# Second phase of a four-layer kernel: sums and turns at other places, and four exponentials ahead of the copy of the heads

## The edit

Places of uses and of VectorE's pieces are changed, and ScalarE's order within half a go. On VectorE the order changes in three spots: `stats` comes behind the products of pair 2, and the first sum of pair 2 ahead of the row maximum of place 4; the second sum of pair 3 comes ahead of the row maximum of place 16; the second sum of pair 1 ahead of the weights of pair 3. The other pieces keep their order. On ScalarE the fourth exponential of a half go now precedes `pair_att`, the copy of the heads, and the use at place 2i + 3 precedes both of the second copies (`move`) instead of standing between them.

```diff
-    USES = {0: "xnT", 1: "v0", 2: "back2", 4: "v1", 5: "v2", 6: "v3", 7: "q0", 9: "k1", 10: "q1", 11: "q2", 13:
-            "back3", 16: "k0", 18: "y0", 19: "y1", 20: "y2", 21: "out", 22: "back0", 24: "back1", 29: "q3", 30:
-            "k3", 31: "k2"}
-    PIECES = {1: ["stats"], 2: ["prodA2", "prodB2"], 4: ["first_sum2", "xn"], 6: ["take_v0", "beats", "count1",
-              "count2"], 8: ["count3", "count4", "take_v1"], 10: ["pick"], 11: ["second_sum2"], 13: ["prodA3",
-              "prodB3", "first_sum3"], 16: ["second_sum3"], 18: ["weights0"], 19: ["weights1"], 23: ["add_out",
-              "prodA0", "prodB0"], 25: ["second_sum0", "prodA1"], 26: ["prodB1"], 27: ["weights2"], 28:
-              ["first_sum1"], 29: ["weights3"], 31: ["second_sum1"]}
+    USES = {0: "xnT", 1: "v0", 2: "back2", 4: "v1", 5: "v2", 6: "v3", 7: "q0", 10: "k1", 11: "q1", 12: "q2", 13:
+            "back3", 16: "k0", 17: "y0", 18: "y1", 19: "y2", 20: "out", 22: "back0", 26: "back1", 29: "q3", 30:
+            "k2", 31: "k3"}
+    PIECES = {2: ["prodA2", "prodB2", "stats"], 3: ["first_sum2"], 4: ["xn"], 6: ["take_v0", "beats", "count1",
+              "count2"], 8: ["count3", "count4", "take_v1"], 9: ["pick", "second_sum2"], 13: ["prodA3", "prodB3",
+              "first_sum3"], 14: ["second_sum3"], 18: ["weights0", "weights1"], 23: ["add_out", "prodA0",
+              "prodB0"], 25: ["second_sum0"], 26: ["prodA1"], 27: ["prodB1", "weights2"], 28: ["first_sum1"], 31:
+              ["second_sum1", "weights3"]}
...
                         exp_ahead(i, 1)
                         exp_ahead(i + 1, 0)
+                        exp_ahead(i + 1, 1)
                         if i == T - 2 and not (kind == "first" and p == 0):
                             pair_att(g - 1, (p - 1) % PAIRS, read_by(b, p, kind))
-                        exp_ahead(i + 1, 1)
+                        small(2 * i + 3)
                         move(i + 1, 0)
-                        small(2 * i + 3)
                         move(i + 1, 1)
```

## The program it belongs to

```python
q = (x @ Wq).reshape(b, t, h, dh).transpose(0, 2, 1, 3)      # h = 8 heads of dh = 64
k = (x @ Wk).reshape(b, t, h, dh).transpose(0, 2, 1, 3)
wv = _topk_mask(gl_v, SEL) * jax.nn.sigmoid(gl_v)            # gl_v = x @ Ws: 5 experts, the best 2
xv = jnp.einsum('btd,edk->btek', x, Wv)
v = jnp.einsum('bthe,btek->bhtk', wv, xv)
probs = jax.nn.softmax(jnp.einsum('bhid,bhjd->bhij', q * scale, k), axis=-1)
attn = jnp.einsum('bhij,bhjd->bihd', probs, v)
mask_o = _topk_mask(gl_o, SEL)                               # gl_o = x @ Wd
out = jnp.einsum('bthe,bthk,ekd->btd', mask_o, attn, Wo)
```

## The kernel as it stood

| What | Value |
|---|---|
| median of 3 runs | 2268.56 us |
| profiled execution, its own time | 2266.79 us |
| its span in the profile | 2265.0 us |
| TensorE busy over the span | 2019.8 us (89%) |
| VectorE busy | 1804.1 us (80%) |
| ScalarE busy | 1467.3 us (65%) |
| row maximum of two score banks, line 1004 | mean 1220 ns, 256 times |
| exponential, line 772 | mean 698 ns, 512 times |
| copy of turned probabilities, line 783 | mean 612 ns, 512 times |

### Its profile

The page is one execution under the profiler, slowest core; times in us unless marked ns, Lnnn a source line. Parts: engine busy times, 40 slices in busy tenths (PEclk is TensorE's granted clock), DMA queues, the critical chain, the costliest instruction groups (busy, mean ns, idle before and its releaser), DMA issues. The chain is left out here.

```text
span 2265.0 us, 50493 instructions
## 1 busy us (share of the span) xinstructions
PE 2019.8 (89%) x16753; PEld 1051.9 (46%) x16753; DVE 1804.1 (80%) x3160; ACT 1467.3 (65%) x3202; POOL 1193.6 (53%) x1306
## 2 busy tenths in 40 slices
PE   6999977999999999999999999848888888888865
PEld 3666652444444444444444444424444444444343
DVE  6788764788988888988888988678887888888344
ACT  5777643776776776776776777526776776777631
POOL 5455424666668766668766667024554554545400
PEclk9999995999999999999999999958999999999987
DMA  3000000000000000000000000021111212121075
GB/s 84 2 2 2 2 17 0 1 1 0 0 0 0 0 0 0 0 0 0 0 0 0 0 0 1 1 58 55 59 55 51 65 48 57 51 64 50 3 246 173
DMA packets 69608, 65.01 MB, mean 29 GB/s; under 512 B 9153, under 2 KB 59938, under 8 KB 69410
## 3 DMA queue, kind: packets, MB, share of 16 engines
q1 hardware_dynamic: 68498, 61.70, 9.0%
q10 hardware_dynamic: 912, 0.79, 0.1%
HBM read 44.90 MB, written 17.56 MB: 28 GB/s over the span
## 5 line engine op out<-in xcount | busy, mean ns | idle before, releaser
L1754 DVE TENSOR_REDUCE c_nmax<-banks 128x2 f32<-128x1024 f32 (+3 forms) x512 | 403.0, 818 | 96.1 <-PE banks L1628 90.9
L736 POOL TENSOR_TENSOR b_vprod<-b_xvg,b_wv 128x1280 f32<-128x1280 f32 x124 | 320.4, 2604 | 275.4 <-DVE b_wv L1033 271.8
L772 ACT ACTIVATE b_prob<-banks,b_nmax 128x512 f32<-128x512 f32 x512 | 350.7, 698 | 40.5 <-DVE b_nmax L1004 40.5
L1442 POOL TENSOR_SCALAR_AFFINE_SELECT c_ex<-c_ex 128x256 f32<-128x256 f32 x512 | 202.8, 408 | 318.0 <-ACT c_ex L1516 214.0
L1004 DVE TENSOR_REDUCE b_nmax<-banks 128x2 f32<-128x1024 f32 x256 | 307.3, 1220 | 70.1 <-PE banks L891 53.8
L1516 ACT ACTIVATE c_ex<-banks 128x512 f32<-128x512 f32 x512 | 277.6, 594 | 94.4 <-PE banks L1643 91.2
L783 ACT ACTIVATE b_probT<-banks 128x512 f32<-128x512 f32 x512 | 289.3, 612 | 74.2 <-PE banks L901 74.2
L901 PEld LDWEIGHTS banks<-ident,b_prob 128*128 128x128 f32 x2048 | 227.1, 142 | 164.3 <-ACT b_probT L783 86.6
L891 PE MATMUL banks<-b_k,b_q 64*128 64x512 f32 x1024 | 273.9, 639 | 15.2 <-ACT b_prob L772 12.2
L901 PE MATMUL banks<-ident,b_prob 128*128 128x128 f32 x2048 | 276.6, 278 | 3.4 <-ACT b_probT L783 3.4
L912 PE MATMUL banks<-b_probT,b_v 128*64 128x512 f32 x1024 | 275.5, 617 | 0.0
(11 more groups left out here) (259 smaller groups left out, 3561.4 us busy)
## 6 DMA issues: line engine op xcount, KB each, us to landing
d_w<-in_L_ffn_w SPq DMA_DIRECT2D x16, 1024.0 KB, 15.2
c_stack<-c_parts SPq DMA_DIRECT2D x186, 64.0 KB, 2.0
c_k<-c_stack SPq DMA_DIRECT2D x124, 96.0 KB
c_q<-c_stack SPq DMA_DIRECT2D x64, 96.0 KB
x<-in_L_attn_x SPq DMA_DIRECT2D x16, 256.0 KB, 2.9
out<-x SPq DMA_DIRECT2D x16, 256.0 KB, 3.7
d_b<-in_L_ffn_w SPq DMA_DIRECT2D x8, 256.0 KB
c_q<-c_shifts SPq DMA_DIRECT2D x64, 12.0 KB
```

The costliest lines, as they stand in the source:

```text
L736: own.ran(nc.gpsimd.tensor_tensor(vprod[:, heads], xvg[:, i, 0:VC].rearrange("p (a e k) -> p a e k", a=1, e=E).to_broadcast([P, H // 2, E, ...
L772: nc.scalar.activation(prob[:, par, hh, i, :], PS[:, 2 * (i % 2) + hh, :], ACT.Exp, bias=nmax[:, par, i, hh:hh + 1], accum_out=den[:, h + ...
L1442: ins = nc.gpsimd.affine_select(out=blocks[:, :, at, :], in_=blocks[:, :, at, :], compare_op=ALU.is_ge, fill=0.0, base=0, pattern=[[0, 2], ...
L1754: last = nc.vector.tensor_reduce(nmax[:, hf, t, hh:hh + 2], PS[:, buf:buf + 2, c0:c0 + (t + 1) * P], AX.X, ALU.max, negate=True)
```

## Measured

Run time went down by 1.1%.

The kernel with the change takes 2243.55 us, median of 4 runs (2239.7 to 2245.48), against 2268.56 us before (2268.51 to 2269.84): a ratio of 0.9886 with a 95% interval of 0.9869 to 0.9903, so 25.0 us less. That is faster than the range given. The profiled execution took 2239.7 us with a span of 2237.9 us.

What follows compares the result with a forecast made beforehand. The prediction took TensorE to bound the second phase, with at most 26.6 us idle to give back. Its terms, -7.7 - 4.5 + 2 = -10.2 us, gave 2258.5 us, range 2249 to 2270.

Steps and rivals of the forecast that it cites:

- its sign: Whole kernel: faster by over 0.2% at chance 0.66, within 0.2% at 0.20, slower by over 0.2% at 0.14.
- the exponentials ahead of the copied heads: ScalarE, second phase: score matmuls wait less for an exponential, 7.7 us in last goes of batches plus 4.5 us in others.
- two late row maxima: VectorE: two row maxima now come 2 us later, behind sums; 2 us taken off the gain.
- TensorE sets the pace: Second phase: TensorE busy 1038.38 of 1065.00 us, so the change can give back at most 26.6 us idle, or add.
- The wait of the turned sums stays: TensorE's turn of finished sums waits for VectorE, 9.3 us in 13 times; expected about unchanged, taken as 0.
- The rival to the other side: Maximum behind the last sum 2.5 us later, TensorE waits about 1 us per batch: about 2276 us; slower by over 0.2%: 0.14.

Runs made afterwards that it cites:

- the heads' copy: Only the copy of the heads moved behind the fourth exponential, all places and the use at 2i + 3 as in the kernel before: 2267.58 us, ratio 1.0001.

## Review

### Why the prediction was right in its sign and wrong in its cause and size

**The main cause is the place of the layer norm's statistics, which the prediction did not price at all.** Moved alone behind the two products of pair 2, they made the kernel 19.2 us faster (2248.76 against 2267.92 us); put back in the whole change, they left 2.9 us of it (2265.04 us). The time was forecast as 2258.5 us, in a range of 2249 to 2270, and is 2243.55 us.

Two terms of the forecast's sum failed. It put 12.2 us of gain on ScalarE's new order, the exponentials ahead of the copied heads; that order alone measured nothing (2267.19 against 2267.82 us). And of VectorE's new order it priced only two late row maxima, as a loss of 2 us; the statistics, put at nothing, gave 19.2 us. That the sign came out was luck: the cause named for it gave nothing by itself.

How it works, in the timelines of a batch. All small results pass through one PSUM bank, MISC, and the products of pair 2 (line 1061) release it for the projection v1 (line 926) on TensorE. Before, VectorE did the statistics first. VectorE's rows, then TensorE's scores and v1:

```profile
1000.37 2.89 DVE L1061 TENSOR_TENSOR b_yprod<-banks,b_w 128x1280 f32<-128x1280 f32 x2
...
1018.33 1.49 DVE L1077 TENSOR_TENSOR b_y<-b_y,b_yprod 128x1280 f32<-128x1280 f32 x1
1020.73 2.36 DVE L1004 TENSOR_REDUCE b_nmax<-banks 128x2 f32<-128x1024 f32 x2 [0.91 <-PE banks L891]
1023.17 2.89 DVE L1061 TENSOR_TENSOR b_yprod<-banks,b_w 128x1280 f32<-128x1280 f32 x2
1025.98 2.25 DVE L1072 TENSOR_TENSOR b_y<-b_y,b_yprod 128x1280 f32<-128x1280 f32 x1
```

```profile
1001.30 2.09 PE L891 MATMUL banks<-b_k,b_q 64*128 64x512 f32 x8
1003.33 0.94 PE L926 MATMUL banks<-b_wvg,b_xnT 128*128 128x400 f32 x2
```

v1 starts 0.07 us after the products end (1000.37 + 2.89 = 1003.26). And 17 us later VectorE ran dry for 0.91 us, waiting for TensorE's scores. With the statistics behind the products alone, VectorE and then TensorE:

```profile
854.36 2.89 DVE L1061 TENSOR_TENSOR b_yprod<-banks,b_w 128x1280 f32<-128x1280 f32 x2 [0.63 <-PE banks L935]
857.16 0.86 DVE L53 BATCH_NORM_STATS2 b_stats<-x 128x6 f32 x4
...
873.86 1.48 DVE L1077 TENSOR_TENSOR b_y<-b_y,b_yprod 128x1280 f32<-128x1280 f32 x1
875.69 2.36 DVE L1004 TENSOR_REDUCE b_nmax<-banks 128x2 f32<-128x1024 f32 x2 [0.35 <-PE banks L891]
878.13 2.89 DVE L1061 TENSOR_TENSOR b_yprod<-banks,b_w 128x1280 f32<-128x1280 f32 x2
880.94 1.59 DVE L1072 TENSOR_TENSOR b_y<-b_y,b_yprod 128x1280 f32<-128x1280 f32 x1
```

```profile
856.28 2.08 PE L891 MATMUL banks<-b_k,b_q 64*128 64x512 f32 x8
858.29 0.94 PE L926 MATMUL banks<-b_wvg,b_xnT 128*128 128x400 f32 x2
```

The products end at 857.25 us, and v1 follows the scores in front of it at 858.29 us without waiting for them. Yet that release by itself gave TensorE almost nothing: v1 starts 2.01 us after those scores start, and before it was 2.03 us. It only bounds what TensorE may gain ahead of it: with ScalarE's new order alone TensorE came 0.48 us sooner, and waited 0.42 us at v1 for the products.

What moved is VectorE's idle time. The 0.91 us behind the gates (the weights of the value experts, with which GpSimd starts) became 0.63 us ahead of the products, where VectorE now waits for the turned heads, and 0.35 us behind the gates. So TensorE's scores come 0.6 us sooner after VectorE's gates than before. (Counted from the last output, the scores are 0.8 us sooner and the gates 0.2 us.) TensorE gains its part at an earlier group of scores, which no longer waits for an exponential. VectorE's row and TensorE's, before and with the statistics moved alone:

```profile
985.66 1.73 DVE L1051 TENSOR_TENSOR b_w<-b_mo,b_rden 128x40 f32<-128x40 f32 x1
...
994.34 1.13 PE L891 MATMUL banks<-b_k,b_q 64*128 64x512 f32 x4 [0.65 <-ACT b_prob L772]
```

```profile
841.57 0.68 DVE L1051 TENSOR_TENSOR b_w<-b_mo,b_rden 128x40 f32<-128x40 f32 x1
...
848.34 2.11 PE L891 MATMUL banks<-b_k,b_q 64*128 64x512 f32 x8
```

The row maxima behind that small product come 0.8 to 0.9 us sooner, counted from the last output, as it takes 0.68 us beside GpSimd's operations instead of 1.73. Which of these shifts came first is not shown, as each engine's rhythm here rests on the others'. An estimate from the rows before: the turned heads (line 935, 998.69 + 0.65) are there at 999.3 us. Products started then end at 1002.2, and statistics behind them at 1003.7 instead of 1003.2. The gates and GpSimd would start 0.5 us later while TensorE's scores stay, which is nearly the whole 0.6 us.

**Why 0.6 us there is worth 1.5 us a batch: a step.** The first sum of pair 3 (line 1072) follows those scores, their row maxima and the products of pair 3 on VectorE, and competes with GpSimd's sums. GpSimd's timeline before, and with the statistics moved alone:

```profile
1024.38 1.28 POOL L742 TENSOR_TENSOR b_vsum<-b_vprod 128x512 f32<-128x512 f32 x1
1025.61 1.27 POOL L743 TENSOR_TENSOR b_vsum<-b_vprod 128x512 f32<-128x512 f32 x1
1026.96 2.39 POOL L745 TENSOR_TENSOR b_vsum<-b_vsum 128x512 f32<-128x512 f32 x1
```

```profile
879.90 1.28 POOL L742 TENSOR_TENSOR b_vsum<-b_vprod 128x512 f32<-128x512 f32 x1
881.14 2.52 POOL L743 TENSOR_TENSOR b_vsum<-b_vprod 128x512 f32<-128x512 f32 x1
```

Before, the sum was asked for at 1025.98 us, when the operation of line 743 had begun at 1025.61; it took 2.25 us instead of 1.48, ended 1.35 us after that operation, and the next one of GpSimd took 2.39 instead of 1.27 us. With the statistics moved alone it is asked for during line 742 and runs before line 743, and that one takes 2.52 us. The Trainium skill, page "SBUF — State Buffer", section "Who interferes with whom", says that a VectorE instruction with two SBUF inputs and a GpSimd instruction that reads SBUF exclude each other for the whole instruction. The traces agree: in these rows one of the pair takes its 1.3 to 1.5 us and the other about that much more, or what was left of that.

Cutting each batch at the start of VectorE's second sum of pair 2, just behind the gates that start GpSimd, and at the end of the first sum of pair 3 shows the step (us, from the rows' starts and lengths of one steady batch each; "asked" is the first sum's start after the cut; "projections" are k1, q1 and q2 one place later, "last sum and turns" the second sum of pair 3 and the uses y0 to `out` moved ahead):

| Kernel | output added to cut | asked | cut to end of sum | to next output | batch |
|---|---|---|---|---|---|
| before | 44.46 | 7.67 | 9.91 | 13.62 | 67.99 |
| ScalarE's order alone | 44.46 | 7.37 | 9.90 | 13.63 | 67.99 |
| projections alone | 44.46 | 7.62 | 9.90 | 13.62 | 67.98 |
| last sum and turns alone | 45.86 | 7.64 | 9.89 | 12.25 | 68.00 |
| change without statistics | 45.60 | 7.44 | 9.89 | 12.25 | 67.74 |
| statistics alone | 44.22 | 7.08 | 8.67 | 13.61 | 66.50 |
| change without sum and turns | 43.83 | 6.94 | 8.67 | 13.61 | 66.11 |
| change without ScalarE's order | 45.20 | 7.19 | 8.67 | 12.55 | 66.42 |
| change without projections | 44.96 | 6.94 | 8.66 | 12.25 | 65.87 |
| the whole change | 44.98 | 6.94 | 8.67 | 12.24 | 65.89 |

The middle stretch has two values only, 9.9 and 8.67 us, and which one it is depends on whether the sum is asked for before or after about 7.3 us, where GpSimd begins the operation of line 743 (1025.61 - 1018.33 = 7.28 in the batch before, and 7.27 or 7.28 in all the others). All kernels with the statistics moved are on the good side, all others on the bad one. This 1.23 us is most of the 1.5 us of the moved statistics; the rest is in the first stretch. What was read is where the sum falls among GpSimd's operations; no run that changed GpSimd's own work was made.

Point by point:

- **"TensorE sets the pace, so the change can give back at most its idle 26.6 us."** This step failed first. TensorE's busy time itself fell by about 14 us with no matmul taken out, as stalls hide in groups of matmuls. By the rows, the batch hangs on a loop of VectorE, TensorE and ScalarE in which each waits for the others, and in which GpSimd's operations set one stretch. The Trainium skill, page "Perfetto Trace Analysis", section "Identifying the Most-Contended Engine", says that a busy share of matmuls is no good measure of how near TensorE is to its peak rate. The trace agrees, with those 14 us, though for another reason: the page names matmuls that look smaller than they are, and here stalls made groups look longer.
- **"The exponential ahead of the copied heads gives 7.7 + 4.5 us."** Alone ScalarE's new order gave nothing (2267.19 against 2267.82 us, ratio 1.0000). The scores did start 0.48 us sooner, as forecast, and TensorE then stood 0.42 us at v1 for the products that the statistics held back. A group of scores behind v1, 1.99 us long instead of 2.26, still brought the sum of pair 3 0.3 us sooner, but it met the same GpSimd operation, at 7.37 us after the cut. The time came back as TensorE's wait for the sums, 14.0 us instead of 7.4 us in ten batches. With the statistics moved alone, ScalarE's order untouched, TensorE's list of waits over the same stretch (566 to 1244 us) is empty. Once the step is taken the order does pay: 66.4 us a batch without it in the change, 65.9 us with it, 4.4 us in all (2247.96 to 2243.55 us). A wait was priced at its length though it was not what set the length of a batch.
- **"The wait of the turned sums stays, 0 us."** Right as a size: alone the sum and its turns made the kernel 0.17% slower, and without them the whole change takes 2244.85 us. The reason was only part of it. The last stretch gets 1.37 us shorter, since a row maximum leaves it, and the first gets 1.40 us longer: TensorE comes to the heads of the next pair 0.9 us later (VectorE waits 1.65 us there instead of 0.75), and a sum behind it takes 0.5 us more beside GpSimd.
- **"Two maxima come 2 us later, take off 2 us."** No run shows such a cost. The two sums of VectorE that move entered the forecast only through these maxima, and the statistics, whose move the change names, not at all: what they stood in front of, the products and the gates that start GpSimd, was left out.
- The rival to the other side, 2276 us, said that the late maximum behind the last sum costs TensorE about 1 us in every batch. The sum and its turns alone did lose, 2271.83 us, but not so: the steady batch stayed at 68.0 us, and the last three batches of the phase took 3.6 us more.

### What to carry to other kernels

Where engines wait for each other in a circle, a wait that a timeline shows is not yet worth its length: cut the steady batch at fixed events and see which stretch a change shortens. Look at where work stands that nobody needs soon, here the statistics of the batch after next: moving it moves its engine's idle time, and with it the moment at which other engines are started. Where a VectorE operation with two SBUF inputs met GpSimd's, a small shift here was worth nothing or a whole operation, 1.23 us.

### What the runs showed of the hardware that was not expected

The same small product of 128 x 40 elements (line 1051) takes from 0.20 to 1.99 us within one batch, with GpSimd's operations around it; in VectorE's timeline after the change:

```profile
1013.40 0.20 DVE L1051 TENSOR_TENSOR b_w<-b_mo,b_rden 128x40 f32<-128x40 f32 x1
...
1013.97 1.99 DVE L1051 TENSOR_TENSOR b_w<-b_mo,b_rden 128x40 f32<-128x40 f32 x1
```

The long one ends at 1015.96 us, just behind a GpSimd product (line 736) that had begun at 1013.57 us; one such takes 2.33 us and so ends at 1015.90. And five kernels with quite different orders on ScalarE, TensorE and VectorE (before, ScalarE's order, the heads' copy, the projections, the sum with its turns) have the same batch of 68.0 us to a few hundredths: in the first, second and fourth the sum's end after the cut is the same to 0.01 us, though it was asked for up to 0.3 us apart, as GpSimd's operation holds it.
